# Column products taken one chunk ahead in three stages, and one-hot rows laid out value-major in bf16

**Profile.** One profiled execution on the slowest core, in us unless ns is written; L12 is line 12 of the kernel. 1 busy time (PEld: TensorE's weight loads), 2 busy tenths in 40 slices (PEclk: granted clock), 3 DMA queues, 4 the chain that ended last, 5 costly groups with the idle time before them and its releaser, 6 DMA issues. The chain is left out here.

```text
span 9589.2 us, 114620 instructions
## 1 busy us (share of the span) xinstructions
PE 6724.0 (70%) x36402; PEld 4521.0 (47%) x36402; DVE 6399.5 (67%) x17141; ACT 1993.9 (21%) x4715; POOL 6107.9 (64%) x6241
## 2 busy tenths in 40 slices
PE   5777777774276766667646999999946666666662
PEld 3555555552144444444434555555524445444452
DVE  6888888884267766776755444444437878778784
ACT  0000000000122232222223111111113433434331
POOL 5666666665655555555535777777657777777775
PEclk9888888885588888888877999999965555555555
DMA  1111111111022222222222222222222222222221
GB/s 55 29 29 29 26 29 29 29 29 35 19 74 64 65 69 69 64 65 74 64 62 68 65 67 67 68 68 68 62 54 45 50 50 53 47 54 53 48 53 30
DMA packets 328633, 498.27 MB, mean 52 GB/s; under 512 B 144152, under 2 KB 288093, under 8 KB 310589
## 3 DMA queue, kind: packets, MB, share of 16 engines
q0 software_dynamic: 199328, 111.99, 8.1%
q10 hardware_dynamic: 32760, 214.49, 6.7%
q1 hardware_dynamic: 96380, 170.32, 6.2%
HBM read 230.35 MB, written 266.00 MB: 52 GB/s over the span
## 5 line engine op out<-in xcount | busy, mean ns | idle before, releaser
L294 PE MATMUL ps<-e_col_parts,e_col_picks 125*128 125x320 bf16 (+1 forms) x28080 | 4356.8, 320 | 934.1 <-DVEq L277 421.9
L294 PEld LDWEIGHTS ps<-e_col_parts,e_col_picks 125*128 125x128 bf16 x28080 | 2856.5, 102 | 2504.8 <-issue 1219.6
L1625 POOL DMA_INDIRECT e_gat<-x,idx x1664 | 1710.2, 1028 | 522.7 <-issue 506.8
L1662 PE MATMUL ps<-w3p,e_h 65*128 65x256 f32 x3328 | 1457.9, 639 | 793.1 <-DVEq L1737 751.5
L1108 POOL DMA_INDIRECT e_gat<-table,idx x1352 | 1291.6, 955 | 1083.2 <-issue 716.9
L325 POOL DMA_INDIRECT e_rows<-in_x,idx x1352 | 1309.6, 969 | 866.3 <-issue 816.1
L325 POOL DMA_INDIRECT e_rows<-table,idx x1352 | 1302.7, 964 | 583.4 <-issue 536.7
L1662 PEld LDWEIGHTS ps<-w3p,e_h 65*128 65x128 f32 x3328 | 1095.2, 334 | 1155.2 <-DVEq L1737 831.0
L308 DVE TENSOR_TENSOR e_col_masked<-ps,e_col_mask 128x320 f32<-128x320 f32 (+1 forms) x936 | 461.7, 502 | 1658.0 <-PE ps L294 1631.9
L624 DVE TENSOR_SCALAR e_onehot_hi<-e_iota_b,e_hist_high 128x128 bf16<-128x128 bf16 x3328 | 879.1, 286 | 104.5 <-PE ps L680 104.5
L625 DVE TENSOR_SCALAR e_onehot_lo<-e_iota_b,e_hist_low 128x100 bf16<-128x100 bf16 x3328 | 867.8, 277 | 0.0
(11 more groups left out here) (289 smaller groups left out, 4771.8 us busy)
## 6 DMA issues: line engine op xcount, KB each, us to landing
rows<-e_acc ACTq DMA_DIRECT2D x52, 2176.0 KB, 7.2
rows<-e_rows SPq DMA_DIRECT2D x104, 512.0 KB, 3.6
hidden<-e_h ACTq DMA_DIRECT2D x104, 512.0 KB, 5.3
e_h<-hidden SPq DMA_DIRECT2D x52, 1024.0 KB, 7.6
e_col_keys<-keys SPq DMA_DIRECT2D x161, 187.5 KB
e_gat<-x,idx POOLq DMA_INDIRECT x1664
rows<-e_out ACTq DMA_DIRECT2D x52, 512.0 KB, 2.7
e_rows<-in_x,idx POOLq DMA_INDIRECT x1352, 2.4
```

The lines of the kernel that those rows point to most:

```text
L294: last = self.nc.tensor.matmul(out, self.picks[:, b, t, c * P:(c + 1) * P], self.parts[:, t, n].rearrange("p f j -> p (f j)"), start=(t == ...
L1625: pool.indirect_dma_start(gat[:, b, j, :], None, g.x3[:, :], bass.IndirectOffsetOnAxis(g.idx[:, b, j:j + 1], 0)).then_inc(s.rows_in[b], 16)
L1662: last = nc.tensor.matmul(g.ps[:, 4 * k + c // 2, (c % 2) * NTP:(c % 2 + 1) * NTP], h2[:, b, at:at + P], g.w3p[:, :], start=True, stop=True)
```

**Timings so far.**

| what | before |
|---|---|
| median of 3 executions | 9587.53 us (9577.99 to 9592.54) |
| profiled execution | 9590.94 us, span 9589.2 us |
| TensorE (PE) busy | 6724.0 us, 70% |
| VectorE (DVE) busy | 6399.5 us, 67% |
| GpSimd (POOL) busy | 6107.9 us, 64% |
| ScalarE (ACT) busy | 1993.9 us, 21% |
| column matmuls (line 294), all stages | 28080, busy 4356.8 us |
| VectorE waits for column products (line 308) | 1631.9 us |
| gathers: first stage / attention / second plain | 1352 each, busy 1309.6 / 1291.6 / 1302.7 us |

**Task.**

```python
def _L0_gnn_ref(X, W, src_idx, dst_idx):
    agg = jax.ops.segment_sum(X[src_idx], dst_idx, num_segments=N_NODES)
    return agg @ W

def _L1_gnn_ref(h, W_gat, attn_l, attn_r, W_ih, W_hh, b_ih, b_hh, src, dst):
    feat = (h @ W_gat).reshape(N, H, F)
    el = jnp.einsum('nhf,hf->nh', feat, attn_l)
    er = jnp.einsum('nhf,hf->nh', feat, attn_r)
    e = jax.nn.leaky_relu(el[src] + er[dst], 0.2)
    emax = jax.ops.segment_max(e, dst, num_segments=N)
    ee = jnp.exp(e - emax[dst])
    denom = jax.ops.segment_sum(ee, dst, num_segments=N)
    alpha = ee / denom[dst]
    msg = feat[src] * alpha[:, :, None]
    agg = jax.ops.segment_sum(msg, dst, num_segments=N)
    ...

def _L2_gnn_ref(x, W, b, src, dst):
    out_deg = jax.ops.segment_sum(ones, src, num_segments=N_NODES)
    in_deg = jax.ops.segment_sum(ones, dst, num_segments=N_NODES)
    ...
    agg = jax.ops.segment_sum(msgs, dst, num_segments=N_NODES)
    out = agg * in_norm[:, None] @ W + b
    return out

edge_index = jnp.stack([src, dst])
x = _layernorm(x + _L0_gnn_ref(x, L0_gnn_W, src, dst), axis=-1)
x = _layernorm(x + _L1_gnn_ref(x, ..., src, dst), axis=-1)
x = _layernorm(x + _L2_gnn_ref(x, L2_gnn_W, L2_gnn_b, src, dst), axis=-1)
x = _layernorm(x + _L3_gnn_ref(x, edge_index, edge_attr_4, edge_attr_8, 12500, ...), axis=-1)
```

**Change tried.** In all three stages the columns of a chunk are multiplied and taken one chunk ahead: six products and takes run before the loop, and inside it the products and takes in the iteration of chunk n are those of chunk n+1, and the picks made are those of chunk n+2. In the first stage the one-hot rows of a quarter are made by four `tensor_tensor` compares on bf16 data in place of 32 `tensor_scalar` ones, and are laid out with the value as the outer and the edge column as the inner dimension; the histogram's matmuls so read them with a stride of 8 elements. In the attention stage ScalarE first copies the gathered rows in turned order into a tile `flat`, from which VectorE multiplies; ScalarE's copy out of a chunk moves behind the first two heads of the next; and the takes lie between VectorE's multiplications and scans. The gather buffer is freed when `flat` is made.

```diff
-def radial_tensor(nc, g, pe, rad, h1, r, column=None):
+def radial_tensor(nc, g, pe, rad, h1, r, column):
...
+    for c in range(K2):
+        column(0, 0, c)
     with pe.Fori(0, PAIRS) as i:
...
-                if column is not None:
-                    for c in range(m * K2 // RSTEPS, (m + 1) * K2 // RSTEPS):
-                        column(i, b, c)
+                for c in range(m * K2 // RSTEPS, (m + 1) * K2 // RSTEPS):
+                    column(i + b, 1 - b, c)
...
-            iota_b = sb("iota_b", [P, P], BF16)
-            high, low = sb("hist_high", [P, 2, J]), sb("hist_low", [P, 2, J])
-            onehot_hi = sb("onehot_hi", [P, 2, 2, OH, P], BF16)
-            onehot_lo = sb("onehot_lo", [P, 2, 2, OH, NC_], BF16)
+            iota_b = sb("iota_b", [P, P, OH], BF16)
+            onehot_hi = sb("onehot_hi", [P, 2, 2, NP_, OH], BF16)
+            onehot_lo = sb("onehot_lo", [P, 2, 2, NC_, OH], BF16)
...
-                    nc.vector.tensor_copy(iota_b[:, :], g.iota_i[:, :])
+                    nc.vector.tensor_copy(iota_b[:, :, :], bcast(g.iota_i[:, :], 2, OH))
...
-                    nc.vector.scalar_tensor_tensor(g.low[:, :].rearrange("p (c j) -> p c j", j=KP), low_q, -float(TW), low_digit,
+                    nc.vector.memset(g.low[:, CHUNKS * KP:(CHUNKS + 1) * KP], 0.0)
+                    nc.vector.scalar_tensor_tensor(g.low[:, 0:CHUNKS * KP].rearrange("p (c j) -> p c j", j=KP), low_q, -float(TW), low_digit,
...
-                if k:
-                    col.split_vector(dve)
-                    col.make_picks(dve, 0, 0)
-                dve.drain()
+                dve.drain()
+                col.split_vector(dve)
+                for b in range(2):
+                    col.make_picks(dve, 0, b)
+                col.make_mask(dve, 0, 0)
+                dve.drain()
+                for b in range(2):
+                    dve.wait_ge(s.buf_free[b], 16)
+                for c in range(k):
+                    col.take(dve, 0, 0, c)
+                    dve.drain()
+                    col.put(buf[:, 0, J - k + c, :], c)
                 with dve.Fori(0, PAIRS) as i:
                     for b in range(2):
-                        if k:
-                            col.make_picks(dve, i + b, 1 - b)
-                            dve.wait_ge(s.buf_free[b], 16 * i + 16)
-                            col.make_mask(dve, i, b)
-                            dve.drain()
-                        if k and not first:
+                        dve.wait_ge(s.buf_free[1 - b], 16 * i + (16 + 16 * b))
+                        col.make_mask(dve, i + b, 1 - b)
+                        dve.drain()
+                        if not first:
                             for c in range(k):
-                                col.take(dve, i, b, c)
+                                col.take(dve, i + b, 1 - b, c)
                                 if c:
-                                    col.put(buf[:, b, J - k + c - 1, :], c - 1)
+                                    col.put(buf[:, 1 - b, J - k + c - 1, :], c - 1)
                                 dve.drain()
-                            col.put(buf[:, b, J - 1, :], k - 1)
-                            dve.drain()
+                            col.put(buf[:, 1 - b, J - 1, :], k - 1)
                         if first:
-                            cols = bass.ds(i * (2 * J) + b * J, J)
-                            nc.vector.tensor_copy(high[:, :, :], hi[:, :, cols])
-                            nc.vector.tensor_copy(low[:, :, :], lo[:, :, cols])
-                            dve.drain()
                             for q in range(J // OH):
                                 h = q % 2
                                 mine = range(q * k // (J // OH), (q + 1) * k // (J // OH))
                                 for c in mine:
-                                    col.take(dve, i, b, c)
+                                    col.take(dve, i + b, 1 - b, c)
                                 dve.wait_ge(oh_used[h], i * (J // OH) + (b * (J // OH) + q) // 2 + 1)
-                                dve.nop(nofuse=True)
+                                cols = bass.ds(i * (2 * J) + (b * J + q * OH), OH)
                                 for e in range(2):
-                                    for c in range(OH):
-                                        at = q * OH + c
-                                        nc.vector.tensor_scalar(onehot_hi[:, h, e, c, :], iota_b[:, :], high[:, e, at:at + 1], None, ALU.is_equal)
-                                        nc.vector.tensor_scalar(onehot_lo[:, h, e, c, :], iota_b[:, 0:NC_], low[:, e, at:at + 1], None,
-                                                                ALU.is_equal)
+                                    nc.vector.tensor_tensor(onehot_hi[:, h, e], iota_b[:, 0:NP_, :], bcast(hi[:, e, cols], 1, NP_),
+                                                            ALU.is_equal)
+                                    nc.vector.tensor_tensor(onehot_lo[:, h, e], iota_b[:, 0:NC_, :], bcast(lo[:, e, cols], 1, NC_),
+                                                            ALU.is_equal)
                                 dve.drain().then_inc(oh_made[h], 1)
                                 for c in mine:
-                                    col.put(buf[:, b, J - k + c, :], c)
-                            if k:
-                                dve.drain()
+                                    col.put(buf[:, 1 - b, J - k + c, :], c)
+                        col.make_picks(dve, i + 1, b)
                         dve.wait_ge(s.rows_in[b], (16 * (J - k)) * i + 16 * (J - k))
                         scan_rows(nc, g, dve, i, b, buf, g.carry, D)
                         dve.drain().then_inc(s.scanned[b], 1)
...
+                    col.free_at_first(pe)
+                    pe.wait_ge(col.s.table_made, 1)
+                    for c in range(k):
+                        col.product(pe, 0, 0, c)
                     with pe.Fori(0, PAIRS) as i:
                         for b in range(2):
-                            if k:
-                                for c in range(k):
-                                    col.product(pe, i, b, c)
+                            for c in range(k):
+                                col.product(pe, i + b, 1 - b, c)
                             for q in range(J // OH):
                                 h = q % 2
                                 pe.wait_ge(oh_made[h], i * (J // OH) + (b * (J // OH) + q) // 2 + 1)
                                 pe.nop(nofuse=True)
                                 for e in range(2):
                                     for c in range(OH):
-                                        last = nc.tensor.matmul(g.ps[0:NP_, e, 0:NC_], onehot_hi[:, h, e, c, 0:NP_],
-                                                                onehot_lo[:, h, e, c, :], start=False, stop=False)
+                                        last = nc.tensor.matmul(g.ps[0:NP_, e, 0:NC_], onehot_hi[:, h, e, :, c],
+                                                                onehot_lo[:, h, e, :, c], start=False, stop=False)
...
+        flat = sb("flat", [P, 2, D, J])
...
+        put, flat_made = g.sem("e1_put"), g.sem("e1_flat")
...
             @block.tensor
             def _(pe):
                 col.free_at_first(pe)
                 pe.wait_ge(col.s.table_made, 1)
+                for c in range(k):
+                    col.product(pe, 0, 0, c)
                 with pe.Fori(0, PAIRS) as i:
                     for b in range(2):
                         for c in range(k):
-                            col.product(pe, i, b, c)
+                            col.product(pe, i + b, 1 - b, c)
 
...
+                def turn_in(i, b):
+                    act.wait_ge(put, i * 2 + (b + 1))
+                    act.wait_ge(s.rows_in[b], (16 * (J - k)) * i + 16 * (J - k))
+                    nc.scalar.activation(flat[:, b], gat[:, b, :, 0:D].rearrange("p j f -> p f j"), ACT.Copy).then_inc(flat_made, 1)
+
+                def weights(i, b, heads):
+                    for h in heads:
+                        act.wait_ge(wide_used[h % 2], i * 4 + (b * 2 + h // 2 + 1))
+                        nc.scalar.activation(wide[h % 2][:, :, 1:J], bcast(expo[:, 0, h, 1:J], 1, D), ACT.Exp)\
+                            .then_inc(wide_made[h % 2], 1)
+
+                def turn_out(i, b):
+                    act.wait_ge(s.buf_free[b], 16 * i + 16)
+                    act.wait_ge(s.scanned[b], i + 1)
+                    nc.scalar.activation(acc[:, b, :, 0:H], top[:, b].rearrange("p h j -> p j h"), ACT.Copy)
+                    nc.scalar.activation(acc[:, b, :, H:2 * H], den[:, b].rearrange("p h j -> p j h"), ACT.Copy)
+                    nc.scalar.activation(acc[:, b, :, 2 * H:ROW1], msg[:, b].rearrange("p h f j -> p j (h f)"), ACT.Copy)\
+                        .then_inc(turned[b], 1)
+                    act.wait_ge(turned[b], i + 2)
```

(98 more changed lines are left out.)

41 lines of the change are left out of this document (14 added, 27 removed).

**Outcome.** Change in run time: -4.6%.

The changed kernel takes 9145.03 us (median of 4 executions, 9139.36 to 9146.24) against 9583.58 us for the kernel before (9577.99 to 9592.54). The ratio is 0.954, with a 95% interval of 0.9524 to 0.9557: 439 us less.

A forecast was written before the change was run, and what follows sets the result against it. It saw TensorE and VectorE alternating in the first stage, GpSimd's gathers limiting attention next, and TensorE full in the second plain stage. Terms -180, -545, +120, +70 sum to -535 us; a little off for stalls gives 9,080 us, range 8,970 to 9,230.

The forecast's parts named there:

- first-stage step: First plain stage: four bf16 compares a quarter save 6 us a chunk, later picks give back 2.4 us; 52 chunks, -180 us.
- The attention stage: Attention: column products taken a chunk ahead end VectorE's 12.2 us wait; 34 us a chunk for 44.5, -545 us.
- the second plain stage: TensorE is full, nothing to gain; picks behind the last take add 2.3 us a chunk, +120 us.
- the products ahead of the loops: Each of the three stages begins with six exposed products: +70 us in all.
- Turned rows: Attention: reading rows in turned form should shorten VectorE's four multiplications of about 2.07 us each; no separate gain given.
- the later picks: First stage: ten picks (3.38 us) behind the last quarter hold up the next products, giving back 2.4 us a chunk.
- the strongest way to lose: Strided histogram matmuls several times slower, no bf16 speed, handshakes eating attention's gain: first stage +300 us, kernel near 9,700 us.

**Why the prediction was right in the sum and wrong in its first-stage step.**

The forecast was 9,080 us with a range of 8,970 to 9,230, and 9145.03 us was measured, 439 us less than before. The direction and the main cause were right. That the sum came near was luck: errors of opposite sign cancelled. The attention stage was forecast at -545 us and brought -670, the first stage at -180 and brought nothing, the second plain stage at +120 and cost 170, and the products ahead of the loops at +70 and cost 52.

- **Main cause: in the attention stage VectorE no longer waits for the column products of its own chunk.** The forecast said so, with 34 us a chunk for 44.5, or -545 us. With the attention stage of the change put alone into the kernel before, the kernel took 8923.68 us in place of 9596.7: 673 us less, which is more than the whole change brings. A chunk went from 45.39 to 32.3 us. With the columns ahead and no turned copy it was 33.35 us, and the kernel took 9188.44 us, so 12.0 of the 13.1 us are the products taken ahead. The term was too small for two reasons: 44.5 us came from counting 18 chunks in 800 us, where first and last start give 45.39; and the gathers, 26 at about 1.25 us, set the pace with nothing on top, where the forecast had left 1.5 us a chunk for other stalls.
- **Turned rows.** The forecast had them shorten the four multiplications; they did, from 2.13 to 1.21 us each. With the turned copy alone the kernel took 9303.19 us, 289 us less than before: 3.7 us a chunk directly, and 2.0 us because TensorE's pause fell from 4.82 to 1.97 us and its granted clock was 1.00 in the next product in place of 0.69. On top of the products ahead they bring 43 us, since then the gathers are the limit.
- **First stage: the step that failed.** The forecast said that four bf16 compares a quarter in place of 32 small ones would save 6 us a chunk, with 2.4 us given back by the later picks: -180 us. A chunk took 40.94 us after and 40.98 before, so nothing was gained. The compares are as fast as said (1,000 elements follow each other at 0.6 us, 800 at 0.49 us). The cost that the sum put at nothing is that of reading those rows: it stood in the forecast as the strongest way to lose only. The matmuls that read them with a stride of eight bf16 elements take 0.232 us each in place of 0.091. That makes 14.8 us of histogram a chunk in place of 5.8, so that TensorE has no wait left in the stage, and the first quarter, which VectorE must wait for, takes 4.0 us in place of 1.2. When only half of the matmuls read with the stride, the kernel took 9077.9 us, 67 us less, and their busy time was 553.7 us in place of 771.0. The new order also cost more than the 2.4 us: with the old rows in the new order the kernel took 9311.16 us, and a chunk of this stage 44.35 us, 3.4 us more than before the change. So the new rows do win 3.4 us a chunk, and the order spends them. A kernel with fast compares and all matmuls reading densely was not run.
- **Second plain stage.** The forecast said that the picks behind the last take would make TensorE wait 2.3 us a chunk, +120 us. The mechanism was right and the size too small: the wait is 3.05 us, because between the last take and the picks lie a drain and two reductions (1.36 us from start to start), and the product behind the wait runs at a lower granted clock (0.58 where it took 7.2 us, 5.7 to 5.9 us in other chunks, in place of 4.24). A chunk grew by 3.3 us, or 170 us for the stage. With the picks made behind the third take the kernel took 8981.02 us, 164 us less than the changed kernel.
- **Exposed first products.** The forecast had +70 us for the three stages together. The first chunk ends 24 us later in the first stage and 28 us later in the second plain one. In attention the first chunk's rows are first read 89 us behind the stage's first gather, both before and after: there the first six products were exposed already. That is 52 us.

On the stride, the Trainium skill says in the page SBUF — State Buffer, section Specifications (TRN2), that this memory has lines of 16 bytes and wants at least two hits in a line for full bandwidth. The rows of this change put one element that is read in each 16 bytes, and the trace agrees in direction: 0.232 us against 0.091. On the compares, the Trainium skill's page VectorE: DVE Perf Modes, section What auto-detection actually checks, has a two-source operation take its mode of two elements at once if every tensor is 16-bit with a step of one; the trace agrees, 1,000 elements in 0.6 us, where four f32 multiplications of 1,024 elements take 4.60 us.

**What to carry to other kernels.**

When a consumer takes from a producer one step ahead, ask in the same breath what the producer's own input now waits for: here the picks were moved behind the last take, and TensorE, full before, got a wait of 3 us a chunk. Made three takes earlier, the picks cost it no wait. Price a change of layout on both sides, for the engine that writes and the one that reads. And put a change that reorders several stages into each stage by itself: here one stage alone gives 8924 us, all three together 9145 us.

**What the runs showed of the hardware.**

- A matmul of 125 x 100 in bf16 with both operands read at a stride of 16 bytes takes 0.232 us from one to the next, at a granted clock of 1.00 as at 0.50 (10 of them fall into 2 us of the histogram at either). Read densely it takes 0.091 us on average, and there the clock tells: 32 of them took 2.02 us at 1.00, 16 took 1.91 us at 0.50. So the stride costs nearly four times the time at the high clock and about twice at the low one. The weight load goes from 0.183 to 0.325 us on average. How much of it is the weights and how much the moving operand was not tried.
- VectorE multiplies 1,024 f32 elements in 2.13 us when one operand is read across rows of 160 bytes, and in 1.21 us when it is contiguous, with the other operand in PSUM in both cases.
- TensorE's granted clock fell behind pauses within one chunk: it was 1.00 after 1.97 us of idle and 0.69 after 4.82 us in the attention stage, and 0.58 after 3.05 us in the second plain stage. In the changed attention stage it is 0.61 from 3527.70 to 3535.50 us, behind a pause of 5.48 us; that costs nothing there, as the gathers set the pace.
- The granted clock also fell without any pause: in the changed first stage TensorE ran 180 products and then the strided histogram with no idle time, and the granted clock went from 1.00 up to 1533.40 us, 4.6 us into the histogram, to 0.50 from 1534.00 us on, and was still 0.50 in the first 2 us of the next products.
